# Down products four and five steps behind, the closing low parts and additions on VectorE

**Profiler page.** The page is one execution under the profiler, slowest core; times in us unless marked ns, Lnnn a source line. Parts: engine busy times, 40 slices in busy tenths (PEclk is TensorE's granted clock), DMA queues, the critical chain, the costliest instruction groups (busy, mean ns, idle before and its releaser), DMA issues.

```text
span 169.2 us, 2583 instructions; the slowest of 8 cores (168.1 to 169.2 us)
## 1 busy us (share of the span) xinstructions
PE 161.3 (95%) x818; PEld 132.5 (78%) x818; DVE 129.8 (77%) x269; ACT 124.6 (74%) x226; POOL 74.4 (44%) x72
## 2 busy tenths in 40 slices
PE   7998999999997999999999999899999999999980
PEld 7444888989996798888877878588888888888870
DVE  7979888898998995483893756969887676576783
ACT  3545629999997656668884878687988888888840
POOL 7419530462638574600378276333034321444193
PEclk9999999999999999999999999999999999999998
DMA  6899940089642669944730000000005740000001
GB/s 133 220 274 253 226 137 23 0 192 291 128 71 53 119 150 232 173 81 74 285 125 0 0 0 2 0 0 0 4 4 88 268 187 4 2 0 0 0 0 60
DMA packets 4703, 16.31 MB, mean 96 GB/s; under 512 B 605, under 2 KB 1117, under 8 KB 4434
## 3 DMA queue, kind: packets, MB, share of 16 engines
q1 hardware_dynamic: 3538, 11.54, 24.4%
q0 software_dynamic: 1152, 4.62, 13.9%
HBM read 15.62 MB, written 0.54 MB: 96 GB/s over the span
## 4 chain that ended last, share of the span: by engine, by line
PE 83%; DVE 7%; POOL 3%; ACT 3%; issue 2%; DVEq 0%; POOLq 0%; ACTq 0%
PE ps L761 8%; PE ps L765 8%; PE ps L762 8%; PE ps L810 7%; PE ps L783 7%; PE ps L784 7%; PE ps L628 3%; PE ps L642 3%; PE ps L629 3%; PE ps L630 3%; PE ps L455 3%; PE ps L457 3%; PE ps L456 3%; PE ps L479 3%; PE ps L462 2%
## 5 line engine op out<-in xcount | busy, mean ns | idle before, releaser
L1445 DVE TENSOR_TENSOR hid_lo<-hid,hid_hi 128x496 fp32r<-128x496 f32 x63 | 47.5, 755 | 24.3 <-ACT hid_hi L1040 23.9
L1034 ACT ACTIVATE hid<-ps,start_sb 128x496 f32<-128x496 f32 x64 | 43.2, 676 | 18.2 <-PE ps L765 16.1
L437 POOL TENSOR_TENSOR h<-h,scaled 128x496 f32<-128x496 f32 x15 | 25.5, 1698 | 58.1 <-DVE scaled L1403 58.1
L1040 ACT ACTIVATE hid_hi<-hid 128x496 fp32r<-128x496 f32 x63 | 38.4, 609 | 0.0
L761 PE MATMUL ps<-hl,w_hi 128*128 128x496 f32 x64 | 26.3, 411 | 0.0
L783 PE MATMUL ps<-hid_hi,w_hi 128*128 128x496 f32 (+1 forms) x68 | 25.5, 376 | 0.0
L784 PE MATMUL ps<-hid_hi,w_lo 128*128 128x496 f32 (+1 forms) x68 | 25.4, 374 | 0.0
L765 PE MATMUL ps<-hl,w_hi 128*128 128x496 f32 x64 | 24.8, 388 | 0.0
L762 PE MATMUL ps<-hl,w_lo 128*128 128x496 f32 x64 | 24.7, 386 | 0.0
L810 PE MATMUL ps<-hid_lo,w_hi 128*128 128x496 f32 x60 | 23.3, 388 | 0.6 <-DVE hid_lo L1445 0.6
L628 PE MATMUL ps<-inv_hl,y_hi 124*128 124x248 f32 x48 | 14.4, 300 | 0.9 <-POOL y_lo L399 0.9
(11 more groups left out here) (210 smaller groups left out, 328.6 us busy)
## 6 DMA issues: line engine op xcount, KB each, us to landing
cb<-comb_dram SPq DMA_DIRECT2D x8, 496.0 KB, 8.1
w_lo<-w POOLq DMA_DIRECT2D x6, 512.0 KB, 8.1
w_raw<-w SPq DMA_DIRECT2D x4, 512.0 KB, 19.6
w_raw<-w SPq DMA_DIRECT2D x2, 1024.0 KB, 8.9
inv_hl<-inv_parts POOLq DMA_DIRECT2D x1, 961.0 KB, 8.2
xt<-x_t SPq DMA_DIRECT2D x2, 375.0 KB, 6.1
out_t<-h SPq DMA_DIRECT2D x2, 248.0 KB, 5.5
lag_table<-lag_dft SPq DMA_DIRECT2D x1, 480.5 KB
```

Source lines behind the costliest of these rows:

```text
L437: pool.tensor_tensor(h2[t][:], h2[t][:], scaled[e % 2][:], ALU.add).then_inc(added, 1)
L1034: act.activation(hid[j % NH][:], bank[k % 2][:, 0:TOK], ACT.Relu, bias=col(C_B1 + k)).then_inc(hid_r, 1)
L1040: act.activation(hid_hi[j % NR][:], hid[j % NH][:], ACT.Copy).then_inc(hid_h, 1)
L1445: dve.tensor_tensor(hid_lo[k % NR][:], hid[j % NH][:], hid_hi[k % NR][:].bitcast(F32), ALU.subtract).then_inc(hid_l, 1)
```

**Timings so far.**

- time, median of 3 (lowest to highest): 171.2 us (170.77 to 171.9)
- profiled execution: its own time: 170.91 us
- its span (slowest core): 169.2 us
- PE busy: 161.3 us, 95% of the span
- DVE busy: 129.8 us, 77%
- ACT busy: 124.6 us, 74%
- POOL busy: 74.4 us, 44%
- chain that ended last: PE 83%, DVE 7%, POOL 3%, ACT 3%, issue 2%

**Computes.**

```python
xf = layernorm(h).reshape(-1, 128)
gates = softmax(xf @ Wg + bg)
topv, topi = top_k(gates, 2)
combine = sum(one_hot(topi, 8) * (topv / sum(topv))[..., None], axis=1)
hidden = relu(einsum('td,edf->etf', xf, W1) + b1[:, None, :])   # 8 experts, 128 -> 512
eout = einsum('etf,efd->etd', hidden, W2) + b2[:, None, :]      # 512 -> 128
out = h + einsum('te,etd->td', combine, eout)
```

**Change tried.** The lag of the down products is 4 steps instead of 3, and 5 from step 52 on: at that step no down product is issued, and five follow the last up product. The high and low part of step 62, which VectorE and GpSimd made out of turn, are made by ScalarE and VectorE like all others. VectorE makes both halves of the last addition (before, GpSimd made the first), and each half of the last turn's output is stored by a transfer of its own as soon as it is added.

```diff
-        LATE = STEPS - 2
@@ sync
-            for t in range(T):
+            for t in range(T - 1):
                 sp.wait_ge(added, NE * t + NE)
-                if t == T - 1:
-                    sp.wait_ge(half_added, 1)
                 sp.dma_start(out[:, t], h2[t][:]).then_inc(out_stored, 16)
-            sp.wait_ge(out_stored, 16 * T)
+            for h in range(2):
+                sp.wait_ge(half_added, h + 1)
+                sp.dma_start(out[:, T - 1, half_of(h)], h2[T - 1][:, half_of(h)]).then_inc(out_stored, 16)
+            sp.wait_ge(out_stored, 16 * (T + 1))
@@ gpsimd
-                if t == T - 1 and e == NE - 1:
-
-                    pool.tensor_tensor(h2[t][:, half_of(0)], h2[t][:, half_of(0)], scaled[e % 2][:, half_of(0)], ALU.add
-                                       ).then_inc(added, 1)
-                    return
                 pool.tensor_tensor(h2[t][:], h2[t][:], scaled[e % 2][:], ALU.add).then_inc(added, 1)
...
-                for e in range(NE):
-                    if t == T - 1 and e == NE - 2:
-
-                        n = LATE % NR
-                        pool.wait_ge(late_h, 1)
-                        pool.tensor_tensor(hid_lo[n][:], hid[LATE % NH][:], hid_hi[n][:].bitcast(F32), ALU.subtract
-                                           ).then_inc(late_l, 1)
+                for e in range(NE if t < T - 1 else NE - 1):
                     add(t, e)
@@ tensor
-            LAG = 3
+            LAG, MORE = 4, STEPS - 12
...
-                    if j == LATE:
-                        pe.wait_ge(late_h, 1)
-                    else:
-                        pe.wait_ge(hid_h, min(j + 1, STEPS - 1))
+                    pe.wait_ge(hid_h, j + 1)
                     for h in range(2):
                         high(last_down(h), hid_hi[k % NR][:, half_of(h)])
-                        if h == 0 and j == LATE:
-                            pe.wait_ge(late_l, 1)
-                        elif h == 0:
-                            pe.wait_ge(hid_l, min(j + 1, STEPS - 1))
+                        if h == 0:
+                            pe.wait_ge(hid_l, j + 1)
...
                     up(t, k)
                     if t == 0 and k == 4:
                         prep_turn(0)
-                    if k >= LAG:
-                        down(t, k - LAG)
-                    elif t > 0:
-                        down(t - 1, NE * FC + k - LAG)
-            for k in range(NE * FC - LAG, NE * FC):
+                    j = NE * FC * t + k
+                    if LAG <= j < MORE:
+                        down((j - LAG) // (NE * FC), (j - LAG) % (NE * FC))
+                    elif j > MORE:
+                        down(t, k - LAG - 1)
+            for k in range(NE * FC - LAG - 1, NE * FC):
                 down(T - 1, k)
@@ scalar
-                    if j > 0 and j - 1 != LATE:
+                    if j > 0:
                         hidden_hi(j - 1)
@@ vector
-                    if j == LATE:
-                        scale(t, NE - 2)
-                        continue
-                    if j == LATE - 1:
-
-                        dve.wait_ge(hid_r, LATE + 1)
-                        dve.wait_ge(down_mm, LATE - NR + 1)
-                        dve.tensor_copy(hid_hi[LATE % NR][:], hid[LATE % NH][:]).then_inc(late_h, 1)
-                    dve.wait_ge(hid_h, j + 1 if j < LATE else j)
+                    dve.wait_ge(hid_h, j + 1)
...
                     elif k % FC == 3:
-                        if k > 7 and j < LATE:
+                        if k > 7 and j < STEPS - 1:
                             scale(t, k // FC - 1)
                         elif t > 0 and k == 3:
                             scale(t - 1, NE - 1)
+                    elif j == STEPS - 2:
+                        scale(t, NE - 2)
...
-            dve.wait_ge(scaled_done, NE * T + 1)
             dve.wait_ge(added, NE * T - 1)
-            dve.tensor_tensor(h2[T - 1][:, half_of(1)], h2[T - 1][:, half_of(1)], scaled[e % 2][:, half_of(1)], ALU.add
-                              ).then_inc(half_added, 1)
+            for h in range(2):
+                dve.wait_ge(scaled_done, NE * T + h)
+                dve.tensor_tensor(h2[T - 1][:, half_of(h)], h2[T - 1][:, half_of(h)], scaled[e % 2][:, half_of(h)], ALU.add
+                                  ).then_inc(half_added, 1)
```

More of the change, by code:

```diff
@@ L244, in build @@
         scaled_done, added, out_stored = sem("scaled_done"), sem("added"), sem("out_stored")
-        late_h, late_l = sem("late_h"), sem("late_l")
         down_half, half_added = sem("down_half"), sem("half_added")
```

**Forecast.** The prediction took TensorE to bound the kernel where the change acts, its expert-stage matmuls gapless except at three waits. Gains of 0.6 + 0.8 + 0.2 = 1.6 us gave 169.6 us, range 168.9 to 170.7.

**Outcome.** New time over old: 0.9879, so faster.

| | before | after |
|---|---|---|
| time, median of 4 (lowest to highest) | 171.1 us (170.77 to 171.9) | 169.38 us (168.71 to 171.26) |
| ratio, 95% interval | | 0.9879 (0.9852 to 0.9906) |
| span of the profiled execution | 169.2 us | 167.6 us |
| spans of its eight cores | 168.1 to 169.2 us | 166.4 to 167.6 us |
| PE busy | 161.3 us, 95% | 161.0 us, 96% |

The ratio leaves out a disturbed execution (the 171.26 us). The kernel is 1.2% faster, 0.9 to 1.5% by the interval.

A forecast was written before the change was run, and what follows sets the result against it.

The forecast's parts named there:

- Four steps remove the wait in the middle, 0.6 us: Third matmul of a down step near 108.6 us: a lag of four steps removes TensorE's wait, winning 0.6 us.
- At the end 0.8 of 1.1 us, as the last low part will be 0.2 us late: Closing down steps: five steps of lag win 0.8 of 1.1 us lost; last low part about 0.2 us late.
- VectorE's second addition costs 0.2 us: Behind the last matmuls: VectorE's two scalings and two additions take 1.7 us against 1.5 us before.
- The smaller last store saves 0.4 us: End of the kernel: the last store, half as large, takes 0.4 us less than the 2.5 us from its issue.
- The ring of four buffers could make ScalarE wait and bring the last low part as late as now: Closing steps, lag five: ScalarE waits for each buffer; only middle and store are won, about 170.4 us; no separate chance given.
- The terms of 0.6, 0.8 and 0.2 us: Forecast gains: middle wait 0.6 us, closing matmuls 0.8 us, additions and store behind the last matmuls 0.2 us.
- within 1%: Whole kernel: time within 1% of before, chance 0.51, against 0.45 for faster and 0.04 for slower by over 1%.

**Why the prediction was right, and which terms were off.**

The main cause of the 1.7 us (171.1 to 169.38 us, ratio 0.9879, 0.9852 to 0.9906) is the larger lag between up and down product. TensorE bounds the stage, and the only waits of it that the profile lists after 70 us were three for low parts that were made too shortly before their down product. With the lags changed alone the kernel took 169.49 us; with all other parts of the change and the old lag it took 170.92 us, and before 171.1 us. By the traces, from the first up matmul to the end and averaged over the eight cores, the whole change wins 1.8 us and the lags alone 1.3 us.

- "Four steps remove the wait in the middle, 0.6 us": the mechanism held. With the lag put back to three up to step 52 the wait returned and the time rose to 170.23 us. The size was off in both directions. Counted from start to start the wait and its restart cost 0.88 us, not the 0.6 us that the list of waits shows; but the stretch from the first up matmul to the first closing one won only 0.47 us (0.56 us on average over the cores). TensorE now comes too early to the transposition of the combine weights, which VectorE finishes at its own time, and loses 0.17 us there; 0.08 us more goes at the matmuls that spread the weights; the rest, some 0.15 us, is spread over small differences and I did not trace it to a cause.
- "At the end 0.8 of 1.1 us, as the last low part will be 0.2 us late": too little. The closing matmuls went from 3.68 to 2.65 us, 1.03 us; the low part was ready at 163.23 us and wanted at 163.39 us. I had added up full durations of the low part, the scaling and the next low part, while their starts lie closer (161.33, 161.92, 162.56) than the durations of 0.68 and 0.73 us. That makes 0.18 us of the 0.36 us between "0.2 us late" and the trace; the other half I cannot assign. The margin is 0.16 us: with a lag of four to the end, one wait comes back and closing takes 3.13 us, so the fifth step wins 0.48 us.
- "VectorE's second addition costs 0.2 us": it costs nothing, and this step of the prediction failed. From the start of the first scaling to the end of the last addition I expected 1.7 us against 1.5 us; the traces show 1.50 us (163.81 to 165.31) against 1.53 us (165.10 to 166.63). I took 0.42 us for each half; each does take 0.41 us, but both together only 0.73 us. Before, VectorE's half gained little from GpSimd working beside it: it took 0.64 us and ended at 166.63 us, 0.27 us after GpSimd's (165.65 + 0.71). With GpSimd's half and the one store put back, the additions ended 1.74 us after the last matmul's start instead of 1.57 us.
- "The smaller last store saves 0.4 us": too much. With the additions unchanged in length, the end came 0.22 us nearer to the last matmul (0.24 us on average over the cores). The timed runs cannot resolve it: 169.42 us with the old additions and store against 169.38 us, while in the traces of the eight cores the end then lies 0.32 to 0.40 us farther from the last matmul.
- "The ring of four buffers could make ScalarE wait and bring the last low part as late as now": the first half happened, the second did not. In the changed kernel the last high part started at 161.35 us, 0.67 us after the one ahead of it, released by a matmul of the down product four steps earlier; with a lag of four or three to the end the two start 0.50 us apart. But it was ready at 161.97 us, and VectorE, busy with the scaling, took it up only at 162.56 us. So this wait did not reach TensorE.

The terms of 0.6, 0.8 and 0.2 us came out as 0.47, 1.03 and 0.22 us in the traces. The sum of 1.6 us lay near the measured 1.7 us partly by luck: the middle brought less and the end more than forecast, and within the last term a cost that did not come (0.2 us) and a saving that was half as large (0.22 us for 0.4 us) cancelled. The chances leaned slightly to "within 1%", and it became just over 1%.

The new makers of the closing parts are worth little: with the lags alone the 24 closing matmuls took 2.91 us, with lags and new makers 2.65 us, while under the old lag the new makers took 3.82 us against 3.68 us. What they do is to take GpSimd's 1.62 us low part out of the closing chain once the lag has made room for ScalarE and VectorE.

**What to carry to other kernels.**

Where a stage is bound by TensorE and its gaps are late inputs, put more steps between the product that makes an operand and the one that uses it, as far as the rings allow; a larger lag covers bursts of other work and the drain at the end with the same instructions. Count such a wait from matmul start to matmul start: the list of waits showed 0.6 us where 0.88 us were lost. When TensorE gets ahead, look at every other input that it takes on the way: one of them gave 0.17 us back here. And where the times of single variants lie too close together, compare the changed stretch on all cores: some 0.35 us at the end that the times did not show were there on each of the eight.

**What the runs showed of the hardware.**

VectorE's operations with two inputs in SBUF did not end while a GpSimd operation that had begun before them was running. Kernel before, VectorE, then GpSimd (timeline):

```profile
143.85 0.68 DVE L1445 TENSOR_TENSOR hid_lo<-hid,hid_hi 128x496 fp32r<-128x496 f32 x1
145.19 0.99 DVE L1445 TENSOR_TENSOR hid_lo<-hid,hid_hi 128x496 fp32r<-128x496 f32 x1 [0.67 <-ACT hid_hi L1040]
...
150.60 0.99 DVE L1445 TENSOR_TENSOR hid_lo<-hid,hid_hi 128x496 fp32r<-128x496 f32 x1 [0.67 <-ACT hid_hi L1040]
```

```profile
143.89 1.76 POOL L437 TENSOR_TENSOR h<-h,scaled 128x496 f32<-128x496 f32 x1 [3.65 <-DVE scaled L1403]
149.29 1.76 POOL L437 TENSOR_TENSOR h<-h,scaled 128x496 f32<-128x496 f32 x1 [3.65 <-DVE scaled L1403]
```

GpSimd's additions end at 145.65 and 151.05; the low parts that start within them end at 146.18 and 151.59, 0.53 and 0.54 us later. The low part that starts 0.04 us ahead of the addition keeps its 0.68 us. Over the expert stage of this trace and of the changed kernel's, low parts that began more than 0.1 us into a GpSimd operation all ended 0.52 to 0.58 us after it. The Trainium skill, "SBUF — State Buffer", section "Who interferes with whom", says that a VectorE instruction with two SBUF inputs contends with a GpSimd instruction that reads SBUF, that the ports they share are an exclusive lock, and that the order of issue decides which of the two blocks. The traces agree for VectorE coming second: a low part then took up to 1.45 us instead of 0.68 us. With GpSimd coming second they show less than a full block: its additions that start 0.04 us into a low part take 1.75 to 1.77 us, those that start 0.16 us into one 1.60 to 1.64 us, so the 0.64 us that the low part still runs costs GpSimd 0.14 us.

The scaling reads one operand from PSUM, and its 0.72 us at 162.66 in the kernel before, within GpSimd's low part (162.23 to 163.85), is no longer than its usual 0.73 us. The cast by which VectorE made the high part of step 62 took 1.25 us in the kernel before, where it started 0.80 us into a GpSimd addition and ended 0.28 us after it, and 0.42 us with the lags alone changed, where GpSimd was idle; there is one instance of each.

Where TensorE does not wait, this costs nothing. The wait in the middle may well go back to such a block. Kernel before, VectorE, then GpSimd (timeline):

```profile
105.89 0.16 DVE L1301 SCALAR_TENSOR_TENSOR rs_t<-rs_t,rs_v 124x4 f32<-124x4 f32 x1
106.08 1.15 DVE L1303 SCALAR_TENSOR_TENSOR rs_y<-rs_t,rs_y 124x4 f32<-124x4 f32 x1
```

```profile
105.92 1.30 POOL L385 TENSOR_TENSOR w_lo<-w_raw,w_hi 128x512 fp32r<-128x512 f32 x1
```

Both VectorE rows are small steps of the normalisation, of one shape. The first starts 0.03 us ahead of GpSimd's operation and takes 0.16 us; the second starts within it, takes 1.15 us and ends with it. Behind it VectorE makes the spread weights (107.27) and then, from 107.86 us, the low part that TensorE waits for until 108.59 us. My estimate from these rows: without the 1.0 us lost, that low part would have been ready before TensorE wanted it at 107.80 us, and the wait would have gone without a larger lag. No run moved GpSimd's operation. In the same way, how much of the old closing waits goes back to the 1.25 us cast was not tried by itself.
